# A two-step graph network: projecting messages and degree through a folded weight, in place of h

## The chip, the core and the metric

The kernel runs on one core of one Trainium2 chip. Times are device microseconds of one execution. Engines: PE (TensorE), DVE (VectorE), ACT (ScalarE), POOL (GpSimd) and SP (SyncE, which issues DMAs here).

## What is computed

3125 nodes with 128 features, 53125 directed edges sorted by destination, 32 features per edge:

```python
h = jnp.maximum(_layernorm(x), 0.0)
h0 = h
for _ in range(2):
    edge_input = jnp.concatenate([h[src], h[dst], edge_attr], axis=-1)
    m_ij = relu(edge_input @ We1 + be1) @ We2 + be2
    h = h + segment_sum(m_ij, dst, N)
out = x + h + bias
```

`We1` has 128 rows for the source, 128 for the destination and 32 for the edge features. So the first layer is P[src] + Q[dst] + edge_attr @ W1e + be1 with tables P = h @ W1s and Q = h @ W1d, and W2 can be applied to sums over edges: the step adds S @ W2 + degree * be2, where S is the sum of the relu outputs per destination.

## The kernel before

Nodes lie in 25 tiles of 128 (`NODE_TILES`), edges in 104 groups of 512 (`GROUPS`); a loop turn handles four groups (`U`), so a step has 26 turns (`ITERS`). A group's destinations fit in a window of 64 nodes (checked on the chip; a flag selects an `If` branch, the windowed path, which these inputs take, or an `Else` branch, the general path).

**Start.** SP loads x in 7 batches; DVE normalizes; PE transposes and projects P and Q of step 0 (L508), ACT copies them out (L367, P to `stage`, Q to `norm`), and SP and ACT store them to `p_tab[0]` and `q_tab[0]` in HBM. POOL writes constants and zeroes the two buffers `msgT` (L323), one per step.

**A group.** POOL gathers 128 rows of P per indirect DMA (L331), four per group, three in every fourth group, whose last 128 rows PE fetches by one-hot matmuls from three bf16 parts of P (L556; joined by DVE at L779): 15 gathers a turn. PE forms Q[dst] + edge part + bias as one matmul (L546), DVE adds the gathered rows (L812), ACT applies relu (L423), PE sums over edges with a one-hot of destinations (L569; degrees L575 in step 0), DVE adds the 64-node window into `msgT[s]` (L826) and the degree into `deg_one` (L824). DVE builds the one-hots (L772, L790, L798). The buffers of a group come in fours; a gather waits for the sum at L812 of four groups earlier.

**A finished node tile.** Destinations are sorted, so from the fourth turn on one tile of 128 nodes per turn is complete (`LAG` = 3). In the last group of the turn PE computes W2^T msgT plus be2 times degree for the tile (`update_tiles`, L586 and L587, channels by nodes); DVE adds hT (`update_h`, L838), giving h, and in step 0 copies it back to hT (L841); PE then (`finish_tiles`) projects h to P and Q of step 1 (L597), or, in step 1, transposes h and adds x (L601, L602); ACT copies from PSUM (L436, L448) and stores (L440, L451), and in step 0 writes the first bf16 part (L443), the other two of which DVE adds (L754 to L758). Two tiles are left for the tail behind the loop (`TAIL_TILES`); with them P of step 1 is complete, and POOL starts the gathers of step 1 when `p_stored[1]` says that all of it is in HBM.

**Order and branches.** Each engine's program is written out by hand with semaphores. On each engine a Python loop over the two steps holds an `If`/`Else` of its own, so the programs have the If body of step 0, the Else body of step 0, then those of step 1; on PE, the tail's `update_tiles` and `finish_tiles` stand behind the Else (L673, L674).

Of the kernel before, what the change touches and what calls it, by code (L numbers as in the profile page):

```python
# [6 lines left out]
C = 128  # L29
# [30 lines left out]
def gnn_kernel(nc, x, src_groups, dst_groups, dst_row, src_row, group_base, edge_t, we1, be1, we2, be2, bias,  # L60
# [11 lines left out]
    with ctx:  # L72
# [10 lines left out]
        iota_nodes = sb("iota_nodes", [P, NP])  # L83
        iota_part = sb("iota_part", [P, 1])
        w1sd = sb("w1sd", [C, 2, C])
        w2 = sb("w2", [C, C])
        tail_rows = sb("tail_rows", [2, C])
# [3 lines left out]
        stage = sb("stage", [P, NODE_TILES, C])  # L91
        hT = sb("hT", [C, NP])
        h_tile = sb("h_tile", [C, TAIL_TILES * P])
        tile_out = sb("tile_out", [P, TAIL_TILES, 2, C])
        msgT = [sb(f"msgT{s}", [C, NP]) for s in range(STEPS)]
# [31 lines left out]
        dst_f = sb("dst_f", [P, TILES])  # L127
        onehot_all = norm[:, :, :].rearrange("p t c -> p (t c)")
# [62 lines left out]
        update_prod = sem("update_prod")  # L191
        updated = sem("updated")
        h_kept = sem("h_kept")
        split_link = sem("split_link")
        tile_prod = sem("tile_prod")
        tile_staged = sem("tile_staged")
        stored = sem("stored")
# [3 lines left out]
        W_DMAS, T_DMAS = 3 + 2 * U, 2  # L201
# [20 lines left out]
        def _(sp):  # L222
# [15 lines left out]
            sp.dma_start(tail_rows[1:2, :], bias).then_inc(weights_in, 16)  # L238

# [39 lines left out]
            for b, (t0, n) in enumerate(BATCHES):  # L279
                sp.wait_ge(p_staged, b + 1)  # L280
                sp.dma_start(p_v[0][:, t0:t0 + n, :], stage[:, t0:t0 + n, :]).then_inc(p_stored[0], 16)
            flag = outside_flag(sp)
            for s in range(STEPS):
                with sp.If(flag == 0):
# [11 lines left out]
                with sp.Else():  # L296
                    with sp.Fori(0, GROUPS) as g:
                        general_group(s, g)
# [3 lines left out]
        def _(pool):  # L302
# [6 lines left out]
            nc.gpsimd.iota(iota_nodes[:, 0:WINDOW], pattern=[[1, WINDOW]], base=0, channel_multiplier=0,  # L309
# [12 lines left out]
            for s in range(STEPS):  # L322
                nc.gpsimd.memset(msgT[s][:, :], 0.0).then_inc(msg_zero, 1)  # L323
# [22 lines left out]
            for s in range(STEPS):  # L346
                pool.wait_ge(p_stored[s], 16 * TABLE_DMAS[s])
                with pool.If(flag == 0):
# [5 lines left out]
                with pool.Else():  # L354
                    pool.wait_ge(q_stored[s], 16 * TABLE_DMAS[s])
                    if s == 0:
                        nc.gpsimd.iota(iota_nodes[:, :], pattern=[[1, NP]], base=0, channel_multiplier=0,
                                       allow_small_or_imprecise_dtypes=True).then_inc(all_nodes_ready, 1)
# [5 lines left out]
        def _(act):  # L364
            def stage_table(b, t0, n, banks, prod, staged, to):
                act.wait_ge(prod, b + 1)
                nc.scalar.activation(to[:, t0:t0 + n, :],  # L367
                                     bank[banks + b % 2][:, 0:n * C].rearrange("p (t c) -> p t c", c=C), ACT.Copy
                                     ).then_inc(staged, 1)

            def store_q(b, t0, n):
                act.wait_ge(q_staged, b + 1)
                act.dma_start(q_v[0][:, t0:t0 + n, :], norm[:, t0:t0 + n, :]).then_inc(q_stored[0], 16)

            def part_first(t0, n):

                nc.scalar.activation(p_parts[0][:, t0:t0 + n, 0, :], stage[:, t0:t0 + n, :], ACT.Copy
# [19 lines left out]
            for b, (t0, n) in enumerate(BATCHES):  # L397
# [7 lines left out]
                if b >= 1:  # L405
                    stage_table(b - 1, *BATCHES[b - 1], 0, p_prod, p_staged, stage)
            stage_table(len(BATCHES) - 1, *BATCHES[-1], 0, p_prod, p_staged, stage)
# [3 lines left out]
            for b, (t0, n) in enumerate(BATCHES):  # L411
                stage_table(b, t0, n, 2, q_prod, q_staged, norm)
# [7 lines left out]

            def relu_group(s, i, u):
# [3 lines left out]
            def send_tiles(s, t, first, n=1, split=False):  # L425

                seq = s * TURNS + t
                act.wait_ge(tile_prod, seq + 1)
                rows = bass.ds(t * P, n * P)
# [563 lines left out]
```

## Time and profile before

| | us |
|---|---|
| runs | 1068.8, 1072.3, 1074.16 (median 1072.3) |
| span of the profiled execution | 1070.9 |
| PE busy | 872.1 (81%) |
| POOL busy | 782.7 (73%) |
| DVE busy | 539.4 (50%) |
| ACT busy | 185.7 (17%) |
| mean granted TensorE clock | 0.844 |

The profile gives busy times, waits with their releasers, and the chain of work that ended last. Three stretches matter: the start up to the first gather, two loops of 26 turns, and between and behind them a tail in which only the last tiles are worked on. A wait of an engine costs time only where its work is on the chain; the share of busy time alone doesn't say which engine that is.

### The profile page before, as it was taken

The page shows a single profiled execution, that of the slowest core. Times are in us where ns is not written, and L with a number is a line of the kernel's source. Part 1 is how long each engine was busy: PE and PEld are TensorE (multiplying, and loading weights), DVE is VectorE, ACT ScalarE, POOL GpSimd, SP SyncE. Part 2 cuts the span into 40 slices and gives each one's busy share as a digit, 9 for nine tenths or more (in the row PEclk, how much of TensorE's full clock was granted, in tenths as well). Part 3 has the DMA queues.
Part 4 walks back from the last instruction along what each step waited for, and adds up shares of the span by engine and source line. Part 5 has one row for each costly group of instructions (what it writes and reads, how often), then busy time and mean ns, then how long its engine had stood idle before and what let it go on. Part 6 is the DMA issues. An engine that isn't in the chain of part 4 may idle for free.

```text
span 1070.9 us, 22741 instructions
## 1 busy us (share of the span) xinstructions
PE 872.1 (81%) x5513; PEld 700.3 (65%) x5513; DVE 539.4 (50%) x1453; ACT 185.7 (17%) x375; POOL 782.7 (73%) x795
## 2 busy tenths in 40 slices
PE   4687898897888979889767778788887978878887
PEld 4566676675666767667636566576766767667665
DVE  7754465555555556555533444443544445445443
ACT  4311111111111111112111111111111111111111
POOL 4577777777777777777727777777777777777774
PEclk9897788789988987989868888887887887888788
DMA  4634444444444444344414444343444434444441
GB/s 132 164 106 108 102 109 110 109 110 110 108 109 104 114 103 112 106 106 112 108 54 100 105 104 108 102 112 97 109 107 105 108 102 105 106 107 105 105 104 49
DMA packets 127283, 113.41 MB, mean 106 GB/s; under 512 B 54998, under 2 KB 94812, under 8 KB 127260
## 3 DMA queue, kind: packets, MB, share of 16 engines
q1 hardware_dynamic: 88236, 55.41, 20.5%
q0 software_dynamic: 24960, 51.17, 18.5%
q10 hardware_dynamic: 14064, 6.56, 2.2%
q8 instruction: 10, 0.16, 0.1%
q14 instruction: 13, 0.11, 0.0%
HBM read 104.83 MB, written 8.19 MB: 106 GB/s over the span
## 4 chain that ended last, share of the span: by engine, by line
PE 32%; DMA 26%; issue 18%; POOL 13%; DVE 5%; DVEq 3%; SPq 2%; POOLq 1%; ACT 0%
DMA gath<-p_tab,src_idx 16%; POOL gath L331 13%; PE bank L546 11%; PE bank L556 10%; DMA src_idx<-src_groups 9%; PE bank L569 5%; DVEq L817 2%; PE bank L586 1%; PE bank L587 1%; DVE gath L779 1%; DVE act_in L812 1%; PE bank L601 1%; DVE h_tile L838 1%; DVE msgT L826 1%; PE bank L508 1%
## 5 line engine op out<-in xcount | busy, mean ns | idle before, releaser
L331 POOL DMA_INDIRECT gath<-p_tab,src_idx x780 | 770.9, 988 | 275.6 <-issue 208.9
L556 PE MATMUL bank<-p_parts,src_onehot 128*128 128x384 bf16 x1300 | 314.3, 391 | 25.4 <-DVE src_onehot L772 22.0
L812 DVE TENSOR_TENSOR act_in<-bank,gath 128x512 f32<-128x512 f32 x208 | 143.4, 689 | 298.8 <-DMA gath<-p_tab,src_idx 125.6
L546 PE MATMUL bank<-rhs,lhs 97*128 97x128 f32 x1664 | 276.1, 317 | 10.5 <-DMA rhs<-q_tab 9.5
L423 ACT ACTIVATE act_in<-act_in 128x512 f32<-128x512 f32 x208 | 130.8, 629 | 765.7 <-DVE act_in L812 762.9
L569 PEld LDWEIGHTS bank<-onehot,act_in 128*128 128x128 f32 x1664 | 248.8, 218 | 22.0 <-issue 10.1
L546 PEld LDWEIGHTS bank<-rhs,lhs 97*128 97x128 f32 x1664 | 237.1, 219 | 32.4 <-issue 15.2
L569 PE MATMUL bank<-onehot,act_in 128*128 128x64 f32 x1664 | 236.5, 292 | 2.2 <-DVE onehot L798 1.8
L556 PEld LDWEIGHTS bank<-p_parts,src_onehot 128*128 128x128 bf16 x1300 | 146.9, 115 | 125.2 <-issue 51.3
L772 DVE TENSOR_TENSOR src_onehot<-src_rows,node_ids 128x768 bf16<-128x768 int16 x208 | 117.5, 566 | 0.0
L779 DVE TENSOR_REDUCE gath<-bank 128x128 f32<-128x384 f32 x52 | 29.0, 558 | 168.7 <-PE bank L556 164.8
L790 DVE TENSOR_SCALAR lhs<-dst_rows,window_node 64x512 f32<-64x512 int32 x208 | 101.0, 486 | 24.3 <-issue 21.3
L586 PE MATMUL bank<-msgT,w 128*128 (+2 forms) x96 | 27.0, 367 | 84.3 <-DVE msgT L826 80.0
L798 DVE TENSOR_TENSOR onehot<-rel,iota_nodes 128x256 f32<-128x256 f32 x208 | 84.8, 408 | 0.0
L586 PEld LDWEIGHTS bank<-msgT,w 128*128 128x128 f32 x96 | 16.1, 211 | 90.3 <-issue 83.1
L826 DVE TENSOR_TENSOR msgT<-msgT,bank 128x64 f32 x208 | 43.3, 208 | 2.7 <-PE bank L569 2.3
L601 PE MATMUL bank<-ident,h_tile 128*128 128x128 f32 x50 | 13.9, 365 | 34.4 <-DVE h_tile L838 34.4
L597 PE MATMUL bank<-w1sd,h_tile 128*128 128x256 f32 x50 | 19.2, 473 | 25.6 <-DVE h_tile L838 25.6
L601 PEld LDWEIGHTS bank<-ident,h_tile 128*128 128x128 f32 x50 | 8.5, 214 | 38.2 <-DVE h_tile L838 38.2
L575 PE MATMUL bank<-onehot,ones 128*1 128x64 bf16 x416 | 29.2, 192 | 0.0
L587 PE MATMUL bank<-deg_one,tail_rows 1*128 (+5 forms) x96 | 28.9, 388 | 0.0
L597 PEld LDWEIGHTS bank<-w1sd,h_tile 128*128 128x128 f32 x50 | 8.4, 208 | 29.7 <-DVE h_tile L838 29.5
(58 smaller groups left out, 265.7 us busy)
## 6 DMA issues: line engine op xcount, KB each, us to landing
dst_rows<-dst_row SPq DMA_DIRECT2D x208, 128.0 KB
lhs<-edge_t SPq DMA_DIRECT2D x208, 64.0 KB
gath<-p_tab,src_idx POOLq DMA_INDIRECT x780
rhs<-q_tab SPq DMA_DIRECT2D x208, 32.0 KB
src_rows<-src_row SPq DMA_DIRECT2D x52, 64.0 KB
src_idx<-src_groups SPq DMA_DIRECT2D x208, 2.0 KB
x_sb<-x SPq DMA_DIRECT2D x6, 256.0 KB, 5.9
p_tab<-stage SPq DMA_DIRECT2D x6, 256.0 KB, 2.3
```

The lines of the kernel that those rows point to most:

```text
L331: nc.gpsimd.indirect_dma_start(gath[:, u, j, :], None, p_tab[s], bass.IndirectOffsetOnAxis(ap=src_idx[:, u, j:j + 1], axis=0)).then_inc(ga ...
L423: nc.scalar.activation(act_in[:, u, :, :], act_in[:, u, :, :], ACT.Relu).then_inc(relu_done, 1)
L546: last = nc.tensor.matmul(bank[u][:, j * C:(j + 1) * C], lhs[:, u, j * P:(j + 1) * P], rhs[:, u, :], start=True, stop=True)
L556: last = nc.tensor.matmul(fetched, src_onehot[:, t, :], p_parts[s][:, t, :, :].rearrange("p k c -> p (k c)"), start=(t == 0), stop=(t == N ...
L569: last = nc.tensor.matmul(m[:, 0:WINDOW], act_in[:, u, j, :], onehot[:, u, j, :], start=(j == 0), stop=(j == TILES - 1))
L586: nc.tensor.matmul(bank[6][:, 0:n * P], w2[:, :], msgT[s][:, nodes], start=True, stop=False)
L772: nc.vector.tensor_tensor(src_onehot[:, t0:t1, :], src_rows16[:, :].unsqueeze(1).to_broadcast([P, t1 - t0, P]), node_ids[:, t0:t1, :], ALU ...
L779: nc.vector.tensor_reduce(gath[:, PE_GROUP, TILES - 1, :], fetched.rearrange("p (k c) -> p c k", k=PARTS), AX.X, ALU.add).then_inc(rows_jo ...
L790: nc.vector.tensor_scalar(lhs[0:WINDOW, u, :], dst_rows[:, u, :], window_node[:, bass.ds(k, 1)], None, ALU.is_equal).then_inc(picks_built, 1)
L798: nc.vector.tensor_tensor(onehot[:, u, :, :], rel[:, bass.ds(k, 1), :].rearrange("p g j -> p (g j)").unsqueeze(2) .to_broadcast([P, TILES, ...
L812: nc.vector.tensor_tensor(act_in[:, u, :, :].rearrange("p j c -> p (j c)"), bank[u][:, :], gath[:, u, :, :].rearrange("p j c -> p (j c)"), ...
L826: nc.vector.tensor_tensor(msgT[s][:, bass.ds(base, WINDOW)], msgT[s][:, bass.ds(base, WINDOW)], bank[4 + u % MB][:, 0:WINDOW], ALU.add).th ...
```

## The change

In step 0 the tables of step 1 are no longer computed from h. Since h1 = h0 + S W2 + degree be2, P1 = P0 + S (W2 W1s) + degree (be2 W1s), and likewise Q1. At the start W2 is transposed on PE, multiplied with W1 (`w21`, 128 x 256) and be2 with W1 (`be21`). P0 and Q0 stay in SBUF in one buffer (`base_tab`). A tile is now: ACT copies the tile's messages and degrees (`msg_tile`, `deg_tile`), PE forms nodes by 256 columns directly, DVE adds `base_tab` and writes `tile_out`, ACT stores. In step 1 PE forms S @ W2 + degree * 2 be2 + bias directly as nodes by channels, where S and degree have summed over both steps (one `msgT`, not zeroed between the steps), and DVE adds `x_sb`, into which a new DVE operation (`keep_residual`, 128 x 3200) has added relu(norm) at the beginning of step 0. Both steps now stand in one `If` and both general paths in one `Else` on each engine. Further: one memset of `msgT` in place of two; one more small DMA; the last turn's ACT stores before its last relu; the tail tiles have an output buffer of their own (`tail_out`). The core of the diff:

```diff
@@ SP, weights
+            sp.dma_start(be2_col[:, :], be2.rearrange("o c -> c o")).then_inc(weights_in, 16)
@@ POOL
-            for s in range(STEPS):
-                nc.gpsimd.memset(msgT[s][:, :], 0.0).then_inc(msg_zero, 1)
+            nc.gpsimd.memset(msgT[:, :], 0.0).then_inc(msg_zero, 1)
...
-            for s in range(STEPS):
-                pool.wait_ge(p_stored[s], 16 * TABLE_DMAS[s])
-                with pool.If(flag == 0):
+            with pool.If(flag == 0):
+                for s in range(STEPS):
+                    pool.wait_ge(p_stored[s], 16 * TABLE_DMAS[s])
@@ ACT, behind deg_one
+            act.wait_ge(w2_turned, 1)
+            nc.scalar.activation(w2T[:, :], bank[6][:, 0:C], ACT.Copy).then_inc(w2T_ready, 1)
+            act.wait_ge(weights_in, 16 * W_DMAS)
+            nc.scalar.activation(tail_rows[0:1, :], tail_rows[0:1, :], ACT.Copy, scale=2.0).then_inc(fold_ready, 1)
+            act.wait_ge(folded, 1)
+            nc.scalar.activation(w21[:, :], bank[6][:, 2 * C:4 * C], ACT.Copy).then_inc(fold_ready, 1)
+            nc.scalar.activation(be21[:, :], bank[4][0:1, 0:2 * C], ACT.Copy).then_inc(fold_ready, 1)
...
+            def copy_tile(s, t, first):
+                if not first:
+                    act.wait_ge(tile_prod, s * TURNS + t)
+                nc.scalar.activation(deg_tile[:, :], deg_one[:, bass.ds(t * P, P)], ACT.Copy).then_inc(tile_copied, 1)
+                nc.scalar.activation(msg_tile[:, :], msgT[:, bass.ds(t * P, P)], ACT.Copy).then_inc(tile_copied, 1)
...
+            def windowed_iteration(s, i, tile, last=False, first_tile=False):
                 for u in range(U):
-                    if u == U - 1 and tile and not last:
-                        send_tiles(s, i - LAG, first_tile, split=True)
+                    if u == U - 1 and tile:
+                        send_tiles(s, i - LAG, split=True)
+                    if u == U - 2 and tile:
+                        act.wait_ge(msgs_added, s * GROUPS + i * U)
+                        copy_tile(s, i - LAG, first_tile and s == 0)
@@ PE, behind the projections
+            pe.wait_ge(weights_in, 16 * W_DMAS)
+            nc.tensor.transpose(bank[6][:, 0:C], w2[:, :], ident[:, :]).then_inc(w2_turned, 1)
+            pe.wait_ge(w2T_ready, 1)
+            w1_rows = w1sd[:, :, :].rearrange("p k c -> p (k c)")
+            nc.tensor.matmul(bank[6][:, 2 * C:4 * C], w2T[:, :], w1_rows, start=True, stop=True)
+            nc.tensor.matmul(bank[4][0:1, 0:2 * C], be2_col[:, :], w1_rows, start=True, stop=True).then_inc(folded, 1)
@@ PE, update_tiles (finish_tiles is gone)
+                if n == 1:
+                    pe.wait_ge(tile_copied, 2 * (s * LOOP_TILES + t + 1))
                 for j in range(n):
...
                     if s < STEPS - 1:
+                        o = bank[6][:, j * 2 * C:(j + 1) * 2 * C]
+                        nc.tensor.matmul(o, msgs, w21[:, :], start=True, stop=False)
+                        last = nc.tensor.matmul(o, deg[0:1, :], be21[:, :], start=False, stop=True)
                     else:
                         o = bank[6][:, j * C:(j + 1) * C]
+                        nc.tensor.matmul(o, msgs, w2[:, :], start=True, stop=False)
+                        last = nc.tensor.matmul(o, deg, tail_rows[:, :], start=False, stop=True)
@@ DVE (update_h is gone)
+            def keep_residual():
+                dve.wait_ge(act_norm_done, sum(dve_share(n) < n for _, n in BATCHES))
+                nc.vector.scalar_tensor_tensor(x_sb[:, :, :], norm[:, :, :], 0.0, x_sb[:, :, :], ALU.max, ALU.add
+                                               ).then_inc(residual_kept, 1)
+            def finish_tiles(s, t, first=False, n=1):
+                tile = tile_out if n == 1 else tail_out
+                dve.wait_ge(tile_prod, s * TURNS + t + 1)
+                if s < STEPS - 1:
...
+                    nc.vector.tensor_tensor(tile[:, 0:n, :, :], bank[6][:, 0:n * 2 * C].rearrange(
+                        "p (t k c) -> p t k c", t=n, k=2), base_tab[:, bass.ds(t, n), :, :], ALU.add
+                        ).then_inc(tile_staged, 1)
+                else:
...
+                    nc.vector.tensor_tensor(tile[:, 0:n, 0, :], bank[6][:, 0:n * C].rearrange(
+                        "p (t c) -> p t c", t=n), x_sb[:, bass.ds(t, n), :], ALU.add).then_inc(tile_staged, 1)
@@ DVE, main program: before the first turn of step 0
-                    if s > 0:
+                    if s == 0:
+                        keep_residual()
+                    else:
                         split_tiles(s - 1, LOOP_TILES, TAIL_TILES)
```

## Rows read from the trace of the kernel before

**Rows 1.** The page: span, and its table of groups (busy us, mean ns).
```profile
span 1070.9 us, 22741 instructions
...
L331 POOL DMA_INDIRECT gath<-p_tab,src_idx x780 | 770.9, 988 | 275.6 <-issue 208.9
```

**Rows 2.** The view of waits: us in total, times, longest us.
```profile
POOL gath L331 <- issue: 208.9, 685, 0.3
...
POOL gath L331 <- DMA src_idx<-src_groups: 34.3, 45, 20.9
```

**Rows 3.** The view of line L331: duration ns min/median/max, first and last start.
```profile
L331 POOL DMA_INDIRECT gath<-p_tab,src_idx x780: 943/947/1756, 33.7 to 1058.4; - x195
```

**Rows 4.** Timeline of POOL: start us, us; in brackets idle before, releaser.
```profile
33.67 1.11 POOL L331 DMA_INDIRECT gath<-p_tab,src_idx  x1 [20.86 <-DMA src_idx<-src_groups]
...
213.97 1.36 POOL L331 DMA_INDIRECT gath<-p_tab,src_idx  x1 [0.30 <-issue]
...
538.15 0.94 POOL L331 DMA_INDIRECT gath<-p_tab,src_idx  x1 [0.31 <-issue]
```

**Rows 5.** Timeline of DVE in the tenth turn of step 0 and before.
```profile
201.45 0.69 DVE L812 TENSOR_TENSOR act_in<-bank,gath 128x512 f32<-128x512 f32 x1 [3.05 <-issue]
...
214.10 0.41 DVE L798 TENSOR_TENSOR onehot<-rel,iota_nodes 128x256 f32<-128x256 f32 x1
```

**Rows 6.** Timeline of POOL at the start.
```profile
7.21 5.61 POOL L323 MEMSET msgT<- 128x3200 f32 x2
```

**Rows 7.** Timeline of DVE at the start: the same operation twice.
```profile
10.03 2.86 DVE L712 TENSOR_SCALAR norm<-x_sb,mv,rstd 128x128 f32<-128x128 f32 x1
...
13.31 0.34 DVE L712 TENSOR_SCALAR norm<-x_sb,mv,rstd 128x128 f32<-128x128 f32 x1
```

**Rows 8.** The chain at the start: start us, us, what.
```profile
9.03 3.87 DVE norm L712 x3
```

**Rows 9.** Timeline of PE: the last loop tile of step 0, product and projection.
```profile
533.64 0.48 PE L586 MATMUL bank<-msgT,w 128*128 x2 [1.60 <-DVE msgT L826]
...
540.46 0.70 PE L597 MATMUL bank<-w1sd,h_tile 128*128 128x256 f32 x2 [0.99 <-DVE h_tile L838]
551.04 2.07 PE L597 MATMUL bank<-w1sd,h_tile 128*128 128x256 f32 x4 [0.51 <-DVE h_tile L838]
```

**Rows 10.** The chain between the steps.
```profile
544.32 3.84 issue
548.16 1.22 PE bank L586 x2
549.38 1.16 PE bank L587 x2
...
550.57 0.43 DVE h_tile L838
...
551.04 2.09 PE bank L597 x4
...
553.15 0.61 ACT tile_out L436
...
553.78 1.88 DMA p_tab<-tile_out
...
556.61 1.03 POOL gath L331
```

**Rows 11.** DMA queues from 543 to 549 us.
```profile
q8 instruction: 2, 0.03, 2.7%
```

**Rows 12.** The chain at the end.
```profile
1064.40 0.38 issue
1064.78 0.70 PE bank L586 x2
1065.48 0.64 PE bank L587 x2
...
1066.14 0.43 DVE h_tile L838
1066.57 0.04 issue
1066.62 0.49 PE bank L601 x2
```

**Rows 13.** Groups by line and form: ACT's copy of a 128 x 128 tile.
```profile
L443 ACT ACTIVATE p_parts<-tile_out 128x128 f32 x21 | 6.5, 309 | 23.9 <-issue 23.9
```

More of the change, by code:

```diff
@@ L196, in gnn_kernel @@
         tile_staged = sem("tile_staged")
+        residual_kept = sem("residual_kept")
+        tile_copied = sem("tile_copied")
         stored = sem("stored")
@@ L295, in _ @@
                             load_window(s, i, u)
-                with sp.Else():
+            with sp.Else():
+                for s in range(STEPS):
                     with sp.Fori(0, GROUPS) as g:
@@ L436, in send_tiles @@
[L436 to L441 removed]
+                    act.dma_start(p_tab[s + 1][rows, :].rearrange("(t p) c -> p t c", t=n), tile[:, 0:n, 0, :]
+                                  ).then_inc(p_stored[s + 1], 16)
@@ L445, in send_tiles @@
                 else:
-                    if not first:
-                        act.wait_ge(stored, 16 * t)
-                    nc.scalar.activation(tile_out[:, 0:n, 0, :], bank[6][:, 0:n * C].rearrange(
-                        "p (t c) -> p t c", t=n), ACT.Copy).then_inc(tile_staged, 1)
-                    act.wait_ge(tile_staged, seq + 1)
-                    act.dma_start(out[rows, :].rearrange("(t p) c -> p t c", t=n), tile_out[:, 0:n, 0, :]
+                    act.dma_start(out[rows, :].rearrange("(t p) c -> p t c", t=n), tile[:, 0:n, 0, :]
@@ L645, in _ @@
             pe.wait_ge(bias_ready, 1)
-            pe.wait_ge(weights_in, 16 * W_DMAS)
             pe.wait_ge(p_staged, len(BATCHES))
             pe.wait_ge(q_staged, len(BATCHES))
-            for s in range(STEPS):
-                with pe.If(flag == 0):
+            pe.wait_ge(fold_ready, 3)
+            with pe.If(flag == 0):
+                for s in range(STEPS):
                     pe.wait_ge(parts_ready, len(BATCHES) + s * TURNS)
@@ L663, in _ @@
                     pe.wait_ge(msgs_added, (s + 1) * GROUPS)
-                with pe.Else():
+                    update_tiles(s, LOOP_TILES, False, TAIL_TILES)
+            with pe.Else():
+                for s in range(STEPS):
                     with pe.Fori(0, GROUPS) as g:
@@ L864, in windowed_iteration @@
                 if tile:
-                    update_h(s, i - LAG, first_tile and s == 0)
+                    finish_tiles(s, i - LAG, first_tile)
             def general_group(s, g):
@@ L941, in _ @@
                     add_messages(s, bases[1], (s + 1) * GROUPS - 2, (GROUPS - 2) % U, False)
-                    add_messages(s, bases[2], (s + 1) * GROUPS - 1, (GROUPS - 1) % U, False)
                     if s < STEPS - 1:
                         split_tiles(s, LOOP_TILES - 1)
-                    update_h(s, LOOP_TILES, False, TAIL_TILES)
-                with dve.Else():
-                    if s == 0:
-                        dve.wait_ge(all_nodes_ready, 1)
-                        dve.wait_ge(deg_ready, 1)
-                        nc.vector.memset(marker[:, :], 0.0).then_inc(gen_group_done, 1)
+                    add_messages(s, bases[2], (s + 1) * GROUPS - 1, (GROUPS - 1) % U, False)
+                    finish_tiles(s, LOOP_TILES, n=TAIL_TILES)
+            with dve.Else():
+                dve.wait_ge(all_nodes_ready, 1)
+                dve.wait_ge(deg_ready, 1)
+                keep_residual()
+                dve.wait_ge(residual_kept, 1)
+                nc.vector.memset(marker[:, :], 0.0).then_inc(gen_group_done, 1)
+                for s in range(STEPS):
                     with dve.Fori(0, GROUPS) as g:
```

179 lines of the change are left out of this document (79 added, 100 removed).

## The prediction

> **What bounds the kernel now.** I started with the page's first part and its table of groups. PE has the largest busy share, but GpSimd's gathers are 780 equal instructions that together cover 770.9 us of a 1070.9 us span [rows 1]. So the question was whether GpSimd ever waits for anybody. The view of waits answers it: 685 of the gaps ahead of a gather sum to 208.9 us, that is 0.30 us each, none longer than 0.3; of the 45 that are put down to the index load one is 20.9 us (the start) and the other 44 share 13.4 us, again 0.30 each [rows 2]. The view of line L331 gives the median gather as 947 ns, beside a mean of 988 [rows 1, 3]. A gather and its gap take 1.25 us, and 15 of them make one loop turn of four groups, 18.8 us. From 33.67, where the first gather starts, to 538.15, the last of step 0, is 504.5 us for 389 pitches [rows 4]: 389 x 1.25 = 486 and 18 us more. **Only GpSimd's cadence sets the length of the two loops**; PE's and DVE's idle time follows from it. I checked the distance of the next link: group 33 (numbered from 0) frees its gather buffer when DVE's L812 ends at 201.45 + 0.69 = 202.14, and the buffer's next gather starts at 213.97 [rows 4, 5], so a release could come 11.8 us later and cost nothing.
>
> What lengthens gathers is in one pair of rows. The gather of 213.97 took 1.36 us in place of 0.95; DVE's L798, which reads two SBUF operands, ran from 214.10 to 214.51 [rows 4, 5]. The excess of 0.41 is just that operation. The mean over all gathers, 988 - 947 = 41 ns x 780 = 32 us, has this form: a gather that has run some 0.13 us waits until DVE's two-operand SBUF work is over. L812 has one operand in PSUM; 213.97 is no case of it.
>
> Outside the loops there are three stretches that are serial: the start up to 33.67, the turn between the steps (gathers stop at 538.15 and start again at 556.61), and the end behind the last gather.
>
> **The change part by part**, against the profiled execution's span.
>
> 1. **Start: one memset of msgT less.** The two memsets hold GpSimd from 7.21 for 5.61 us, to 12.82 [rows 6]. DVE's third normalizing operation starts at 10.03 and ends at 12.89, 2.86 us for what takes 0.34 when nothing is beside it [rows 7]; the chain of waits has this L712 in it for 3.87 us [rows 8], and PE's first transpose is behind it. With one memset GpSimd is done at 10.02, and DVE's operation ends at about 10.37. Gain 12.89 - 10.37 = **-2.5 us**, on the path to the first gather. What could be late next are the x tiles, needed one batch at a time; no row here says when the later ones land, so the ends are 0 and -2.5, and I take the full gain because DVE ran on without a wait behind 12.89.
>
> 2. **Start: the fold.** One tiny DMA on SP, behind which SP waits for staged tables anyway; on PE a transpose and two matmuls of 256 columns, on ACT three copies of 0.3 to 0.4 us and one of a row, all behind the last table of Q. PE's matmul of that shape is 0.35 to 0.52 per pass [rows 9]: about 2.1 us, plus ACT's 1.3 us. They lie between ACT's deg_one and PE's first group, and GpSimd gathers four buffers (18.8 us) before it needs anything of them. **0 us**; if the cover went, 3.4 us.
>
> 3. **Start of step 0: keep_residual**, one DVE operation over 128 x 3200 with both operands in SBUF. No row has one so long. The slope: 256 elements took 0.41 and 512 took 0.69 [rows 5], 1.1 ns an element, so 3.5 us. DVE's own delay is covered: GpSimd has four buffers to fill, 18.8 us of gathers, before it needs a sum. But it runs while GpSimd gathers, and by the pair above a gather caught in it waits for its end. The gather's sensitive point comes every 1.25 us, so the loss is 3.4 less 0 to 1.25: 2.1 to 3.4, or nothing if this operation doesn't hold GpSimd. The nearest row says that it does: **+2.7 us**, ends 0 and 3.4. The Trainium skill, SBUF — State Buffer, section "SBUF: two separate sides", has such a lock between VectorE operations with two SBUF inputs and a GpSimd operation that reads SBUF, held for the whole instruction; by it the figure stands as it is, and it speaks against this operation; without the lock the term is 0 and the sum 2.7 us less.
>
> 4. **Loops.** PE loses finish_tiles (0.7 us busy and its wait for DVE at each turn's end); its product is 256 wide in step 0, some 0.5 us more, and it now waits for ACT's copies of the tile. DVE trades L838 and L841 for one sum of 0.42. ACT gets two copies of 0.3. None of this reaches the 11.8 us of slack, so the cadence stays: **0 us**. What can move is how often gathers meet L798 and L772: 32 us in all now, and the phase of DVE's work to the gathers shifts by some 0.5 us in part of each turn. I take +-4 us for this.
>
> 5. **Turn between the steps.** Now [rows 10]: the last sum lands at 544.32; PE does nothing for 3.84; W2 product and degree row to 550.54; DVE 0.43; projection 2.09; ACT's copy 0.61; p_tab issued at 553.78, landed 1.88 later, first gather at 556.61. In the 3.84 us an instruction fetch shows on queue q8 [rows 11]: PE leaves the If by jumping over step 0's Else. With one branch the code goes straight on. The same place in step 1 waits 0.38 [rows 12]; I take this: -3.46. Then the work: four 256-column matmuls of two passes in step 0. At the rate of L586 at the end, 0.70 a pair just after other work [rows 12], 2.6 to 2.8; at the slow rate of L597, 2.09 for four passes, 4.2 [rows 10]. Without the fetch PE comes from its sums almost without a pause, as in step 1, so the fast one: 2.7 against 4.99 from 548.16 to 553.15, -2.3. DVE's sum over 512 columns is 0.69 as L812 against ACT's 0.61, +0.1. Sum **-5.7**, ends -1.5 (fetch stays, slow matmuls) and -6.5 (GpSimd's 0.95 from landing to gather shrinks without an If of its own).
>  Against it: in the last turn PE's update must wait for ACT's two copies. It now starts at 533.64 as soon as DVE's sum is there [rows 9]; two copies at 0.31 [rows 13], started at about the same time as PE's product was and overlapping a little, put it 0.35 later by estimate, and the wider matmuls add 0.4. Rows of group 103 wait for that: **+0.75**, ends 0.3 and 1.5.
>
> 6. **End.** Now [rows 12]: 0.38, L586 0.70, L587 0.64, DVE 0.43, then L601 and L602 four pairs 1.54, ACT 0.38, out. After: four pairs of the same size as the latter, 1.54, DVE 0.43, out. Less 0.70 + 0.64 + 0.43 + 0.04 of hand-offs, and 0.05 more for DVE than ACT: -1.8, and +0.2 for the copies of the last turn: **-1.6**. And PE must now jump once over both Else bodies. That was 3.84 when it missed; it starts beside DVE's sum and the last store (about 2.9 us), so **+0.3**, ends 0 and 1.
>
> Sum: -2.5 + 2.7 - 5.7 + 0.75 - 1.6 + 0.3 = -6.05. Span 1070.9 - 6.05 = 1064.85. The median of the three runs, 1072.3, lies 1.4 above the span, so the forecast is 1066.25, written **1066.2 us** (-0.57%).
>
> **Rivals.**
> - **The fetch moves in place of going away.** For it: the stall is a jump over unneeded code, and code for step 2 is still beyond what was executed; the Else bodies are only moved behind. Against: nothing is jumped at the turn any more. Price: -3.46 lost, 1069.7. The Trainium skill, Runtime: NRT & Kernel Launch, section "Instruction fetch mechanics", has prefetch purely sequential and a taken branch out of the window as a stall; by it the forecast stands and the stall comes back only at the end.
> - **keep_residual holds nobody.** For it: L812 and the sums with a PSUM operand overlap gathers all the time. Against: both its operands are in SBUF, as L798's. 1066.2 - 2.7 = 1063.5.
> - **Slower: gathers meet DVE more often.** Each turn loses now 32 / 52 = 0.6 us to the lock. ACT's copies delay PE's fourth group, so join_rows, L812 and the next L772 and L798 (0.55 and 0.41 us) come later against a fixed cadence of 1.25. If one more of them per turn hit a gather in full, 0.41 x 46 turns = +18.9, 1085; it is slower by over 0.5% from +0.25 us a turn (11.4 of it pay for the -6). Against: a random phase already gives about what is seen, and step 0 and step 1 have different phases but close lengths (504.5, and 501.8 from 556.61 to 1058.4 [rows 3, 10]).
> - **The change's own aim is nothing:** the h products are off the path in the loops. That is so in my sum too: all of the gain is at the start, turn and end. If the start's gain too were taken by late x tiles, 1068.7.
>
> **How the numbers follow.** A measurement of this kernel tells about 0.5% (5.4 us) from no change; the bound for faster is 1066.9, for slower 1077.7. Forecast with its phase noise 0.50; fetch stays 0.15; residual free 0.15; start's gain gone 0.10; more meetings 0.10. Of the forecast's case some 0.3 of the 0.5 is below 1066.9, of the residual case nearly all, of phase luck the rest: faster 0.50, within 0.43, slower 0.07. The range takes the sum's ends at the turn (+4) and the lock (+-4) and the residual case: 1059.5 to 1072.
>
> **What would show it.** The first gather at 31.2 in place of 33.67; one gather of about 3.7 us around 40; 778 gaps of 0.30 as before and loops within 4 us of 504 and 502; from the last gather of step 0 to the first of step 1 13.5 us in place of 18.5; no stall before PE's tail product; from the last gather to the end 11.2 in place of 12.5. A gap ahead of gathers of more than 0.3 in the loops would break the whole argument, as would a first gather that is not earlier.

## The result, and the profile after

| | before | after |
|---|---|---|
| median us (runs) | 1071.59 (1068.8 to 1074.16, 4) | 1082.55 (1081.19 to 1085.11, 4) |
| span of the profiled execution | 1070.9 | 1083.2 |
| mean granted TensorE clock | 0.844 | 0.829 |

The ratio is 1.011 [1.008, 1.014]: the changed kernel is slower by 1.1%, where 0.6% faster was forecast (1066.2 us, range 1059.5 to 1072). The profiled execution after is the longest of its four (1085.11 us), so its span differs by 1.3 us more than the medians do. Cut at the first and last gather of each step, the two spans differ like this (us; the lines of the code moved, L331 is now L320, L812 L804, L779 L771, L790 L782, L798 L790, L772 L764):

| | start, to first gather | step 0 | turn | step 1 | end, from last gather |
|---|---|---|---|---|---|
| before | 33.67 | 504.48 | 18.46 | 501.74 | 12.55 |
| after | 29.93 | 523.38 | 17.25 | 499.15 | 13.49 |
| difference | -3.74 | **+18.90** | -1.21 | -2.59 | +0.94 |

The whole loss is in step 0's loop. Of its 18.90 us the sum had priced 2.7, for keep_residual, which took 2.6 there; the other 16.3 are in a place that it had priced at nothing. The page and the view of waits of the kernel after, to be read against [rows 1, 2] (page: busy us, mean ns; waits: us, times, longest):

```profile
span 1083.2 us, 22415 instructions
...
L320 POOL DMA_INDIRECT gath<-p_tab,src_idx x780 | 787.3, 1009 | 273.4 <-issue 223.4
```
```profile
DVE gath L771 <- PE bank L558: 248.5, 50, 6.2
POOL gath L320 <- issue: 223.4, 733, 0.3
...
DVE act_in L804 <- DMA gath<-p_tab,src_idx: 60.3, 41, 3.8
...
POOL gath L320 <- DMA src_idx<-src_groups: 25.8, 20, 20.0
```

GpSimd still waits for nobody inside the loops: 733 gaps sum to 223.4 us, none above 0.3. What grew is the gather itself, 988 to 1009 ns in the mean. The windows view, of the gathers' line alone (stretch, its us, busy us and instructions, granted clock, DMA share, GB/s), says in which step; first the kernel before, then the kernel after:

```profile
33.60:539.20 505.60, 386.79 (x390) 0.85 0.43 110
556.60:1059.50 502.90, 384.08 (x390) 0.83 0.41 103
```
```profile
29.90:554.30 524.40, 405.75 (x390) 0.84 0.41 106
570.50:1070.70 500.20, 381.54 (x390) 0.82 0.39 104
```

405.75 - 386.79 = 18.96 us for the same 390 gathers: that is step 0's +18.90. In step 1 the same subtraction gives -2.54, against -2.59. So **the loops differ by the time that gathers are held**, to within 0.1 us. Of step 0's 390 gathers 32 took over 1.5 us; before there were 4. One turn of them, in the timelines of GpSimd and of DVE (start us, us):

```profile
357.55 1.09 POOL L320 DMA_INDIRECT gath<-p_tab,src_idx  x1 [0.30 <-issue]
358.94 1.76 POOL L320 DMA_INDIRECT gath<-p_tab,src_idx  x1 [0.30 <-issue]
361.00 1.75 POOL L320 DMA_INDIRECT gath<-p_tab,src_idx  x1 [0.31 <-issue]
363.06 0.94 POOL L320 DMA_INDIRECT gath<-p_tab,src_idx  x1 [0.30 <-issue]
```
```profile
359.07 0.47 DVE L782 TENSOR_SCALAR lhs<-dst_rows,window_node 64x512 f32<-64x512 int32 x1
359.47 0.41 DVE L790 TENSOR_TENSOR onehot<-rel,window_ids 128x256 f32<-128x256 f32 x1
359.81 0.67 DVE L804 TENSOR_TENSOR act_in<-bank,gath 128x512 f32<-128x512 f32 x1
360.40 0.54 DVE L764 TENSOR_TENSOR src_onehot<-src_rows,node_ids 128x768 bf16<-128x768 int16 x1
...
361.13 0.47 DVE L782 TENSOR_SCALAR lhs<-dst_rows,window_node 64x512 f32<-64x512 int32 x1
361.53 0.40 DVE L790 TENSOR_TENSOR onehot<-rel,window_ids 128x256 f32<-128x256 f32 x1
```

The gather of 358.94 would reach its sensitive point (0.13 after its start) at 359.07, just as L782 begins, and its excess, 1.76 - 0.94 = 0.82, puts its release at 359.89: the end of L790, 359.47 + 0.41 = 359.88. It then runs its remaining 0.81, GpSimd pauses 0.30, and 0.13 later the next gather is sensitive: 359.89 + 0.81 + 0.30 + 0.13 = 361.13, just as DVE's next L782 begins. DVE works here group behind group without a wait, and from the end of one L790 to the next L782 it takes 361.13 - 359.88 = 1.25 us, which is a gather and its gap. **Being held synchronizes GpSimd with DVE, so that the next gather meets the same pair of operations, and in most cases is held as well**: 29 gathers of step 0 started at this point, 0.115 to 0.14 us before an L782, and 21 of them were held, for 0.80 us or more; the other 8 took 0.94. Over the turns of step 0 behind the first, the second group of a turn carries 1.08 us of this excess where it carried 0.20 before; the first group carries 0.2 less than before, the last two together under 0.1 less (all from the durations less 0.945).

Why DVE now works group behind group shows ahead of that. PE in another turn of step 0, from its timeline (in brackets: idle before, releaser):

```profile
347.38 1.22 PE L594 MATMUL bank<-w,msg_tile 128*128 128x256 f32 x2 [3.35 <-ACT msg_tile L429]
348.54 1.22 PE L595 MATMUL bank<-be,deg_tile 1*128 1x256 f32 x2
349.68 2.08 PE L548 MATMUL bank<-rhs,lhs 97*128 97x128 f32 x8
351.55 2.45 PE L558 MATMUL bank<-p_parts,src_onehot 128*128 128x384 bf16 x7
```
```profile
346.41 0.20 DVE L818 TENSOR_TENSOR msgT<-msgT,bank 128x64 f32 x1
...
354.04 0.56 DVE L771 TENSOR_REDUCE gath<-bank 128x128 f32<-128x384 f32 x1 [5.66 <-PE bank L558]
```

PE stands still until ACT's copy is there, then runs the wider product, and only behind it forms the last group's pre-activation and fetched rows; DVE's join of that group stands 7.6 us behind L818. In the median of step 0's turns L818 to join is 7.56 us, before it was 5.14: **+2.4 us a turn**. Meanwhile three groups of gathers have landed, and when the join comes DVE runs through them in one row. DVE waits 248.5 us for PE's fetched rows in place of 164.8, and 60.3 us for gathers in place of 125.6. In step 1 (5.49 to L771 behind PE's product, 3.99 before) the delay is there too, but step 1 adds no degrees, and the gap between an L790 and the next L782 is 1.12 us, not 1.25.

### The profile page after: what moved, and what is told of

It is laid out like the page before. It is cut to its first block, busy times and chain, and to the rows that moved or that the text cites. A ratio compares the mean times of both kernels' runs of the same rounds, so it can differ in the third digit from the quotient of the medians.

```text
span 1083.2 us, 22415 instructions
## 1 busy us (share of the span) xinstructions
PE 865.8 (80%) x5376; PEld 683.9 (63%) x5376; DVE 535.5 (49%) x1430; ACT 195.0 (18%) x423; POOL 796.3 (74%) x794
## 4 chain that ended last, share of the span: by engine, by line
PE 36%; issue 21%; DMA 18%; POOL 13%; DVE 5%; DVEq 3%; ACT 1%; SPq 1%; ACTq 1%; POOLq 0%
POOL gath L320 13%; PE bank L548 12%; DMA gath<-p_tab,src_idx 11%; PE bank L558 10%; DMA src_idx<-src_groups 6%; PE bank L571 5%; PE bank L594 3%; PE bank L595 3%; DVEq L809 2%; DVE act_in L804 1%; PE bank L577 1%; ACT msg_tile L429 1%; PE bank L598 1%; PE bank L599 1%; DVE gath L771 1%
## 5 line engine op out<-in xcount | busy, mean ns | idle before, releaser
L320 POOL DMA_INDIRECT gath<-p_tab,src_idx x780 | 787.3, 1009 | 273.4 <-issue 223.4
L548 PE MATMUL bank<-rhs,lhs 97*128 97x128 f32 x1664 | 283.1, 323 | 2.8 <-DMA rhs<-q_tab 2.0
L804 DVE TENSOR_TENSOR act_in<-bank,gath 128x512 f32<-128x512 f32 x208 | 142.7, 686 | 246.2 <-issue 163.0
L571 PEld LDWEIGHTS bank<-onehot,act_in 128*128 128x128 f32 x1664 | 241.9, 213 | 24.0 <-issue 12.8
L771 DVE TENSOR_REDUCE gath<-bank 128x128 f32<-128x384 f32 x52 | 29.0, 557 | 248.5 <-PE bank L558 248.5
L764 DVE TENSOR_TENSOR src_onehot<-src_rows,node_ids 128x768 bf16<-128x768 int16 x208 | 116.6, 562 | 0.2 <-ACT src_rows L454 0.2
L782 DVE TENSOR_SCALAR lhs<-dst_rows,window_node 64x512 f32<-64x512 int32 x208 | 101.8, 490 | 20.6 <-issue 15.4
L790 DVE TENSOR_TENSOR onehot<-rel,window_ids 128x256 f32<-128x256 f32 x208 | 84.7, 407 | 0.0
L594 PE MATMUL bank<-w,msg_tile 128*128 128x256 f32 x46 | 25.4, 651 | 71.1 <-ACT msg_tile L429 71.1
L598 PE MATMUL bank<-w,msg_tile 128*128 128x128 f32 x46 | 14.3, 401 | 79.1 <-ACT msg_tile L429 79.1
L598 PEld LDWEIGHTS bank<-w,msg_tile 128*128 128x128 f32 x46 | 8.9, 241 | 82.3 <-ACT msg_tile L429 78.4
L594 PEld LDWEIGHTS bank<-w,msg_tile 128*128 128x128 f32 x46 | 10.2, 277 | 74.2 <-ACT msg_tile L429 70.1
L818 DVE TENSOR_TENSOR msgT<-msgT,bank 128x64 f32 x208 | 43.1, 207 | 2.4 <-PE bank L571 2.2
L595 PE MATMUL bank<-be,deg_tile 1*128 1x256 f32 x46 | 26.5, 674 | 0.0
L816 DVE TENSOR_TENSOR deg_one<-deg_one,bank 1x64 f32 x104 | 21.1, 203 | 2.4 <-PE bank L577 2.2
L577 PEld LDWEIGHTS bank<-onehot,ones 128*1 128x1 bf16 x416 | 15.1, 82 | 7.2
```

What stands on the lines that cost most here:

```text
L320: nc.gpsimd.indirect_dma_start(gath[:, u, j, :], None, p_tab[s], bass.IndirectOffsetOnAxis(ap=src_idx[:, u, j:j + 1], axis=0)).then_inc(ga ...
L548: last = nc.tensor.matmul(bank[u][:, j * C:(j + 1) * C], lhs[:, u, j * P:(j + 1) * P], rhs[:, u, :], start=True, stop=True)
L571: last = nc.tensor.matmul(m[:, 0:WINDOW], act_in[:, u, j, :], onehot[:, u, j, :], start=(j == 0), stop=(j == TILES - 1))
L577: last = nc.tensor.matmul(m[0:1, WINDOW:2 * WINDOW], ones[:, :].bitcast(bf16)[:, 1:2], half, start=(j == 0), stop=(j == TILES - 1))
L594: nc.tensor.matmul(o, msgs, w21[:, :], start=True, stop=False)
L595: last = nc.tensor.matmul(o, deg[0:1, :], be21[:, :], start=False, stop=True)
```

## Experiments

**Theory.** PE's product, in front of the last group's work in its queue, makes the join late; DVE then runs groups back to back at a pitch that meets the gathers' cadence, and gathers are held in trains. **Rivals:** the new operations themselves hold gathers (L824, the wider L835); it is the delay alone, whatever DVE's pitch; or a chance alignment that any small edit removes.

### 1. The product behind the last group's work

The changed kernel with two pieces of PE's order exchanged:

```diff
 for u in range(U):
-    if u == U - 1 and tile:
-        pe.wait_ge(msgs_added, s * GROUPS + i * U)
-        update_tiles(s, i - LAG, first_tile and s == 0)
     pre_activation(s, i, u, first and s == 0)
     if not (first and s > 0):
         fetch_rows(s, i, u, first)
+    if u == U - 1 and tile:
+        pe.wait_ge(msgs_added, s * GROUPS + i * U)
+        update_tiles(s, i - LAG, first_tile and s == 0)
```

> The changed kernel with PE's tile product moved behind the fetch of the turn's fourth group, so that join_rows no longer waits for ACT's copies and for the product; no work is taken away. Theory (late join): join_rows came some 2.4 us later per turn in step 0, DVE then ran three groups back to back instead of at the pace of landing gathers, and in each turn two gathers met L782 and L790. With the product out of the way the gathers of step 0 last 505 to 509 us from first to last (523.4 in the changed kernel), DVE's wait for landed gathers comes back from 60 us to over 100, and the time is 1065 to 1070. Rival (the new operations themselves, ACT's copies and DVE's wider sum of a tile, hold the gathers): they are all still there, step 0 stays at 520 or more and the time at 1080 or more.

Measured: 1063.25 us (10 runs, 1058.05 to 1068.26), ratio to the kernel before 0.9931 [0.9899, 0.9964]. Span 1056.2: start 30.20, step 0 501.20, turn 15.49, step 1 496.19, end 13.12. The gathers' line in the windows view, and two waits:

```profile
30.00:532.50 502.50, 383.57 (x390) 0.87 0.41 111
546.80:1044.20 497.40, 378.51 (x390) 0.84 0.39 104
```
```profile
DVE act_in L804 <- DMA gath<-p_tab,src_idx: 247.2, 138, 4.8
...
DVE gath L771 <- PE bank L558: 37.3, 37, 2.8
```

Step 0 is shorter by 22.2 us with the same instructions, more than the theory had asked for. The join now finds its rows almost ready (37.3 us of waiting in place of 248.5); DVE waits for the gathers, one group at a time, and only 6 gathers of step 0 take over 1.5 us, the one behind keep_residual (3.10) among them, no two in a row. The new operations are all still there, so they aren't what costs the 19 us, keep_residual's 2.6 apart.

### 2. The delay alone, in the kernel before

```diff
         update_tiles(s, i - LAG, first_tile and s == 0)
+        for _ in range(2):
+            nc.tensor.matmul(bank[6][:, 2 * C:4 * C], w2[:, :],
+                             w1sd[:, :, :].rearrange("p k c -> p (k c)"), start=True, stop=True)
```

> The kernel before with two extra 128 x 256 float32 matmuls into an unused part of bank 6 behind update_tiles in each loop turn: only PE's way to join_rows gets longer, by about 2.4 us at the slow clock. Theory (late join): the loop of step 0 goes from 504.5 to 515 to 525 us, its excess in the second group's gathers; step 1, where DVE's group is one operation shorter, moves by less than 4. Time 1080 to 1090. Rival (GpSimd's slack of some 9 us covers any delay of PE, and the loss comes from the operations that the change adds on ACT and DVE): both loops stay within 4 us of 504.5 and 501.7, time 1068 to 1076.

Measured: 1079.83 us (4 runs), ratio 1.0111 [1.0057, 1.0165]; span 1078.0, step 0 511.87, step 1 501.93, turn 20.07. The join came 0.99 later behind PE's product (5.68 for 4.69), not 2.4. With less than half of the delay step 0 lost 7.4 of the 18.9 us, and 14 gathers took over 1.5 us (4 before, 32 after). So lateness costs in the kernel before as well, and step 1 didn't move, as expected. Step 0 came out 3 us under what was expected (515 at least), because the two matmuls are a smaller delay than I had meant them to be. The turn's +1.6 belongs to the matmuls too.

### 3. DVE's pitch changed, the delay left

The changed kernel with one tiny DVE operation more in every group of both steps. It has one operand in PSUM, as L804 has, and was meant to hold no gather:

```diff
     dve.wait_ge(msgs_summed, seq + 1)
     if not first:
         dve.wait_ge(msgs_added, seq)
+    nc.vector.tensor_tensor(tick[:, :], window_ids[0:1, :], bank[4 + u % MB][0:1, 0:WINDOW], ALU.add)
```

> The changed kernel with one more small DVE operation per group (1 x 64, one operand in PSUM, about 0.13 us in the stream) in both steps. Theory of the pace: in step 0 the free gap of DVE between the end of L790 and the start of the next L782 is 1.25 us, which is exactly the pitch of a gather, so a gather that was held and let go at the end of L790 sends the next one into the next L782. One operation more makes the gap 1.38 in step 0 and about 1.25 in step 1: the excess of the second group's gathers in step 0 (0.48 and 0.50 us per turn) falls to under a half, step 0 to 508 to 516 us; step 1 goes up from 499.2 by 5 to 18 us. Rival (any late join costs this, whatever the gap): step 0 stays at 520 to 527 and step 1 at 497 to 502.

Measured: one run, 1079.04 us; span 1077.2, step 0 516.42, step 1 497.42. The gap in step 0 is 1.38 us, and consecutive gathers over 1.5 us fall from 11 pairs to 5, but 30 gathers still take over 1.5. Step 0 is 7 us shorter than in the kernel after. That is not clear of the spread: both kernels of experiment 4 leave step 0 as it is in the kernel after, and theirs took 521.71 and 518.19 us, with 9 and 8 pairs. So this run doesn't show that more work on DVE gains anything. The edit isn't neutral either: 25 gathers of step 0, with 10.0 us of excess together, were let go at the end of the added operation (L816), as here, where the gather's release, 280.35 + 1.81 - 0.81 = 281.35, is at the operation's end, 281.37:

```profile
280.35 1.81 POOL L321 DMA_INDIRECT gath<-p_tab,src_idx  x1 [0.30 <-issue]
```
```profile
281.17 0.20 DVE L816 TENSOR_TENSOR tick<-window_ids,bank 1x64 f32<-1x64 f32 x1
```

In step 1 the theory missed: its gap rose to 1.25, and it did not get 5 to 18 us worse but 1.7 better, as the rival had it. The trace shows more than that. DVE did run back to back there, and 26 gathers started at the point from which step 0's trains grow; 25 of them passed unheld. One, with the L783 that begins 0.13 behind it:

```profile
667.14 0.94 POOL L321 DMA_INDIRECT gath<-p_tab,src_idx  x1 [0.30 <-issue]
```
```profile
667.26 0.47 DVE L783 TENSOR_SCALAR lhs<-dst_rows,window_node 64x512 f32<-64x512 int32 x1
```

### 4. The late join and the pitch, apart and together, in step 1

Two kernels on the changed one: the first delays PE in step 1 alone, the second does that and adds the tiny operation in step 1 alone.

```diff
         update_tiles(s, i - LAG, first_tile and s == 0)
+        for _ in range(2 * s):
+            nc.tensor.matmul(bank[6][:, 2 * C:4 * C], w2[:, :], w21[:, :], start=True, stop=True)
```
```diff
+    if s == 1:
+        nc.vector.tensor_tensor(tick[:, :], window_ids[0:1, :], bank[4 + u % MB][0:1, 0:WINDOW], ALU.add)
```

> The changed kernel with two extra 128 x 256 float32 matmuls behind the tile product in step 1 alone, so that join_rows comes as late there as in step 0 or later. In step 1 DVE's group lacks the degree sum, and the gap between L790 and the next L782 is about 1.12 us when groups run back to back, not 1.25. Theory of the pace: step 1 pays less per turn than step 0 does; it stays under 508 us (499.2 in the changed kernel). Rival (any late join costs the same): step 1 goes to 515 to 523. Step 0 is untouched, 519 to 525 in both.

> As the one with two extra matmuls in step 1, and in step 1 one more small DVE operation per group (1 x 64, one operand in PSUM), which brings DVE's gap to 1.25 us, the pitch of the gathers. Theory of the pace: step 1 now takes the train of held gathers as step 0 does, 512 to 523 us, 6 us or more above its pair without the small operation. Rival (any late join costs the same): both within 3 us of each other.

Measured (one run each): 1091.52 and 1103.84 us. Step 1 is 502.12 us with the delay alone (after: 499.15), and **523.57 us with the delay and the tiny operation**. The join stands 6.84 and 6.75 us behind the product, the same; what differs is the gap, 1.12 against 1.25 us. The windows view of the gathers' line for step 1, first without and then with the operation:

```profile
572.10:1075.50 503.40, 384.51 (x390) 0.85 0.39 103
```
```profile
565.00:1089.80 524.80, 405.93 (x390) 0.83 0.38 99
```

One operation of 0.20 us more on DVE per group, 104 times, and gathers are held 21.4 us longer. Only one of them (0.1 us) is let go at the end of the added operation, so here it holds next to nothing itself. Gathers over 1.5 us: 5 without, 32 with it. The second kernel's timelines in step 1 show the train of the changed kernel's step 0 again, to the hundredth (829.77 + 0.13 + 0.81 = 830.71, the end of L793; 1.26 on, 831.97 starts the next L785, and 831.84 + 0.13 is 831.97):

```profile
829.77 1.76 POOL L321 DMA_INDIRECT gath<-p_tab,src_idx  x1 [0.30 <-issue]
831.84 1.76 POOL L321 DMA_INDIRECT gath<-p_tab,src_idx  x1 [0.30 <-issue]
```
```profile
829.91 0.47 DVE L785 TENSOR_SCALAR lhs<-dst_rows,window_node 64x512 f32<-64x512 int32 x1
830.30 0.41 DVE L793 TENSOR_TENSOR onehot<-rel,window_ids 128x256 f32<-128x256 f32 x1
...
831.97 0.47 DVE L785 TENSOR_SCALAR lhs<-dst_rows,window_node 64x512 f32<-64x512 int32 x1
```

In the first kernel, with the gap of 1.12, the gather behind a held one starts together with the next L784 and not 0.13 ahead of it. It is then let go at L784's end (0.34 us, 11 of 18 such gathers) or not held (7), so little is lost:

```profile
827.81 1.19 POOL L320 DMA_INDIRECT gath<-p_tab,src_idx  x1 [0.30 <-issue]
829.31 1.29 POOL L320 DMA_INDIRECT gath<-p_tab,src_idx  x1 [0.30 <-issue]
```
```profile
829.30 0.47 DVE L784 TENSOR_SCALAR lhs<-dst_rows,window_node 64x512 f32<-64x512 int32 x1
```

With experiment 3, step 1 has now been run at both gaps and at both delays:

| step 1 of | gap on DVE | product to join | first to last gather | gathers over 1.5 us |
|---|---|---|---|---|
| kernel after | 1.12 | 5.49 | 499.15 | 0 |
| experiment 3 | 1.25 | 5.7 | 497.42 | 1 |
| experiment 4, first | 1.12 | 6.84 | 502.12 | 5 |
| experiment 4, second | 1.25 | 6.75 | 523.57 | 32 |

Neither the pitch alone (-1.7) nor this delay alone (+3.0) costs much; together they cost 24 us, far outside the 5 us by which like steps differ. The rival that delay alone does it, whatever the pitch, is out. That the gap must be 1.25 isn't shown: at 1.38 experiment 3's step 0 was hardly shorter, with the added operation holding gathers there. So is a chance alignment that any small edit removes: pairs of gathers over 1.5 us in a row stand in step 0 of all five kernels that keep the product early there (516 to 523 us), and in neither of the two that move it. **Open** is what decides at the edge: of the gathers that started 0.115 to 0.14 us before the pair, 1 of 26 was held in experiment 3's step 1 and 29 of 31 here, at the same gap and to the hundredth at the same place. No row shows the difference.

### 5. keep_residual out of the gathers' way

The changed kernel with the operation moved from step 0's start to the turn, where no gather runs:

```diff
     for u in range(1 if s == 0 else U):
         build_src_onehot(s, 0, u)
-    if s == 0:
-        keep_residual()
-    else:
+    if s > 0:
         split_tiles(s - 1, LOOP_TILES, TAIL_TILES)
...
     add_messages(s, bases[2], (s + 1) * GROUPS - 1, (GROUPS - 1) % U, False)
+    if s == 0:
+        keep_residual()
     finish_tiles(s, LOOP_TILES, n=TAIL_TILES)
```

> The changed kernel with keep_residual moved from the start of step 0 to the tail of step 0, where DVE waits for PE's product anyway and GpSimd has no gather to issue. Theory: the one gather that took 3.57 us becomes an ordinary one; from the first gather to the last of step 0 it is 2.6 us less, the rest is as it was (the turn between the steps within 0.5 of 17.25 us), time 2 to 3 us under the changed kernel, 1079 to 1083. Rival (the gather's delay was absorbed by the later ones): no difference beyond 1 us in that stretch.

Measured: one run, 1082.5 us; span 1080.7, step 0 519.83, turn 17.39 (after: 17.25). Step 0 is 3.55 shorter, which by itself is within the spread of like steps (518.19 to 523.38); what the profile does show is that the one gather of 3.57 is gone, 2.6 of it, and that the longest gather of the kernel is now 2.19 us. The turn paid 0.1: DVE works there beside PE's product.

### 6. Experiments 1 and 5 together

> The changed kernel with both moves: PE's tile product behind the fetch, and keep_residual in the tail of step 0. Nothing is left out. If the two terms add up (late join and the one long hold), step 0 takes 498 to 502 us from first to last gather against 501.2 with the product moved alone, no gather is longer than 2.2 us, and the time is 1058 to 1064. If they don't (the shift of DVE's early turns matters more than the hold), it is 1063 or more, as with the product moved alone.

Measured: **1062.28 us** (6 runs, 1055.71 to 1064.91), ratio 0.9912 [0.9885, 0.994], which is faster than both kernels. Span 1053.9, step 0 498.18, step 1 496.73. In step 0 that is 3.0 less than experiment 1, of which 2.2 is the gather of 3.10 that stood behind keep_residual there; in time the two intervals overlap, so the second edit's share is shown by the profile only.

### 7. The branches and the memset, alone

The kernel before, with its arithmetic unchanged, with both steps in one `If` per engine (the tail's work inside it) and the second memset moved behind the flag:

```diff
-            for s in range(STEPS):
-                with sp.If(flag == 0):
+            with sp.If(flag == 0):
+                for s in range(STEPS):
...
-            for s in range(STEPS):
-                nc.gpsimd.memset(msgT[s][:, :], 0.0).then_inc(msg_zero, 1)
+            nc.gpsimd.memset(msgT[0][:, :], 0.0).then_inc(msg_zero, 1)
...
             flag = outside_flag(pool)
+            nc.gpsimd.memset(msgT[1][:, :], 0.0).then_inc(msg_zero, 1)
```

> The kernel before with only two parts of the change: one If for both steps on each engine (PE's tail product then stands straight behind the loop), and the second memset of msgT moved behind GpSimd's read of the flag, where it no longer stands beside the normalization. Theory: first gather 2.5 to 3.7 us earlier than 33.67, and the 3.84 us in which PE waited for instructions between the steps go down to under 0.5, so the turn goes from 18.46 to about 15; loops within 5 us of 504.5 and 501.7. Time 1062 to 1067. Rival for the turn (the fetch has to be paid somewhere as the code is as long): the turn stays within 1 us of 18.46.

Measured: 1067.01 us (9 runs), ratio 0.9938 [0.991, 0.9966]. Start 32.03 (-1.6, less than expected), turn 15.22 (-3.2), loops 503.62 and 500.74, end 14.09 (+1.5). The chain between the steps, to be read against [rows 10]:

```profile
542.26 0.21 DVE msgT L836
542.47 0.04 issue
542.51 1.22 PE bank L593 x2
543.74 1.16 PE bank L594 x2
```

0.04 us stand where 3.84 stood. These two parts of the change pay by themselves, 0.6% together.

## Why the prediction was wrong

**Term 4, the loops at 0 us, is the step that failed: the loops cost 16.3 us in step 0, with keep_residual's 2.6 taken off its 18.90, and gave back 2.59 in step 1.** The prediction said: "None of this reaches the 11.8 us of slack, so the cadence stays: **0 us**." The slack is real and was never used up: all gaps ahead of gathers remain 0.30. But slack measures when a buffer is released; a gather is held by what DVE does at the moment at which it starts, and that has no slack. I had seen this ("what can move is how often gathers meet L798 and L772") and gave it +-4 us, on the thought that phases are random. They are not: the gather behind one that was held to the end of L790 comes to its sensitive point 1.24 us later, and DVE, when it runs back to back, begins its next L782 after 1.25.

**The rival that came true is "Slower: gathers meet DVE more often"**, at a chance of 0.10. Its path (ACT's copies, PE's fourth group, the join, then DVE's work against a fixed cadence) is the one the trace shows. Its price, +18.9, equals step 0's loss only by accident: it had 0.41 in each of 46 turns of both steps; measured are 16.3 us in the 23 turns of step 0 that have a tile, 0.71 in each, with keep_residual's 2.6 beside them, and nothing in step 1. The argument I set against it, a random phase, was the false one.

**The delay was mis-sized.** Term 4 took some 0.5 us, and term 5, for the last turn, 0.35 for ACT's copies and 0.4 for wider matmuls, 0.75 together; measured are 0.52 for the copies (L818 to the product: 0.97 for 0.45) and 1.90 from the product to the join (6.59 for 4.69). Products ran at 1.22 and 1.22 us, and the first half of the group's work behind them at a slow rate as well.

**Start, -2.5:** the step held, the total was luck. DVE's normalizing group ends at 8.38 + 1.98 = 10.36 in place of 12.90, as worked out. But the first gather moved 3.74. SP issued the first index load at 25.62 in place of 28.88, 3.26 earlier, and the gather started 4.31 behind it in place of 4.79. In the other kernels with the same start as the changed one this load was issued at 25.57 to 27.50 and the gather started 4.33 to 5.84 behind it, so that their first gathers stand at 29.97 to 33.31, the latest only 0.4 ahead of the kernel before, though DVE's group ends at 10.36 in all of them. What sets this was not tried.

**Fold, 0:** held; the first gather of step 0 came before it, at 29.93, and its copies at 34 to 38 beside gathers.

**keep_residual, +2.7:** held, +2.62 in this execution (2.2 in the four other kernels that have the operation there, where the gather started later in it). The operation took what the slope gave, 3.48, and the gather behind it waited for its end. The rows of the two timelines:

```profile
38.92 3.48 DVE L824 SCALAR_TENSOR_TENSOR x_sb<-norm,x_sb 128x3200 f32<-128x3200 f32 x1
```
```profile
39.64 3.57 POOL L320 DMA_INDIRECT gath<-p_tab,src_idx  x1 [0.30 <-issue]
```

The gather ends 0.81 behind the operation's end, and experiment 5, which takes the meeting away, takes the long gather away. By the lock that the Trainium skill describes (SBUF — State Buffer, section "SBUF: two separate sides"), held for the whole of a VectorE operation with two SBUF inputs against a GpSimd one that reads SBUF, the trace agrees.

**Turn, -5.7 + 0.75:** measured -1.21. The stall ahead of PE's product went as forecast, 0.04 us for 3.84, here as in experiment 7. The sequential prefetch of the Trainium skill (Runtime: NRT & Kernel Launch, section "Instruction fetch mechanics"), by which a taken branch out of the fetched window stalls, fits that. The chain after:

```profile
562.23 0.21 DVE msgT L818
562.44 0.04 issue
562.48 1.22 PE bank L594 x2
563.71 1.15 PE bank L595 x2
564.85 1.15 PE bank L594 x2
566.00 1.16 PE bank L595 x2
...
567.19 0.70 DVE tail_out L835
...
567.91 1.79 DMA p_tab<-tail_out
```

Two numbers were off. The product took 4.7 us, not 2.7: I had taken the fast rate because PE would come from its sums almost without a pause, and the granted clock from 562 to 568 is 0.50, the 1.2 GHz level. It had fallen ahead of the product: 1.00 from 555.6 to 558.9, 0.50 from 559.0 to 562.4, where PE was in its last sums. The end of the range (4.2) was nearer. And last gather to last sum is 562.44 - 553.31 = 9.1 us where it was 544.32 - 538.15 = 6.2: +2.9, not +0.75, the same late product as in the loop. Experiment 1 removes that lateness, and its turn is 15.49.

**End, -1.3:** measured +0.94. Last gather to last sum is as before, 5.93 for 6.04. The four pairs took 2.98 (0.80 + 0.72 + 0.72 + 0.74, granted clock 0.50) where 1.54 was taken, so from the last sum to the issue of the last store the gain is 0.7 (3.51 for 4.21). All of the loss, and more, lies behind that issue: 4.05 us to the end of the span in place of 2.28. Term 6 had 0.3 for PE's jump over the Else bodies there. Experiment 7 makes such a jump too and has 2.45; the kernels with the changed program have 2.88 to 4.05. Whether it is the jump isn't shown by any run.

Signs at the end of the prediction: the gap above 0.3 that "would break the whole argument" never appeared, and the first gather came earlier. Neither sign of error appeared and the loop still grew; the argument needed a third, the durations of the gathers in each step.

## What to carry to other kernels

Where two engines can hold each other, slack on semaphores doesn't price a shift: ask at what point of the first engine's instruction the second one's operations begin when it runs back to back, and compare the durations of the held instruction step by step. Work that nobody waits for (here a finished tile's product) belongs behind the work of the current group in its engine's queue, or the wait in front of it delays everything downstream; that exchange alone was worth 22 us of step 0. Take the slow clock for matmuls in a serial tail unless a row shows otherwise.

## What was not expected of the hardware

Holds can come in trains: 0.20 us more of harmless work on DVE per group cost 21 us in a step with a late join (502.12 to 523.57) and nothing in the same step with a less late one (499.15 to 497.42). A gather that starts at the edge of the pair is held in full or not at all, 29 of 31 in the one case and 1 of 26 in the other. The pair L782 and L790 holds a gather from the start of the one to the end of the other, 0.81 us, although L782 reads only one large operand; so two operations next to each other can act as one. A gather that starts together with the first is let go at its end, after 0.34. And PE's tail products ran at a granted clock of 0.50 although PE had summed right before: that sum ran at this level too, 1.94 us where the one ahead of it took 1.08. At the turn before the change the granted clock was 1.00 from 540 to 544 and 0.50 from 549 on.
